# Expert tiles: both products over the full 128x128 array, and the results' maximum on ScalarE

### What does this kernel compute?

```python
b, k, d = x.shape                      # 8 x 512 tokens, d = 256, 32 experts, hidden size H = 64
x_flat = x.reshape(-1, d)
logits = x_flat @ router_w.T + router_b
routed_idx = jnp.argmax(logits, axis=-1)

def expert_mlp(w1, b1, w2, b2):        # w1: 256 x 64, w2: 64 x 256
    h = jax.nn.relu(x_flat @ w1 + b1)
    return jax.nn.relu(h @ w2 + b2)
y_all = jax.vmap(expert_mlp)(weights1, bias1, weights2, bias2)
out_flat = y_all[routed_idx, jnp.arange(n)]
...
h = h + _L1_ffn_ref(_layernorm(h, axis=-1), ...)
```

### What does the change do?

The tile `hT` gets 128 rows, cleared to zero once ahead of the loop, before its row 64 is set to one. The first product takes 128 columns of the weight block as its stationary operand rather than 64, and writes 128 PSUM rows, of which the upper 64 are not read. The second product contracts over 128 rows rather than 65; the surplus rows are zero in `hT` and in the weight block. The result's maximum with zero goes from VectorE to ScalarE, which does two of them between its load and its store.

```diff
-        yT, hT, res = sb("yT", [P, 2, EC, P]), sb("hT", [EH + 1, 2, P]), sb("res", [P, UNROLL, E])
+        yT, hT, res = sb("yT", [P, 2, EC, P]), sb("hT", [P, 2, P]), sb("res", [P, UNROLL, E])
...
-                    last = nc.tensor.matmul(g.PS[0:EH, 2 + j % 2, 0:P], w[:, j, e * EH:(e + 1) * EH], yT[:, j % 2, e],
+                    last = nc.tensor.matmul(g.PS[:, 2 + j % 2, 0:P], w[:, j, e * EH:e * EH + P], yT[:, j % 2, e],
                                             start=(e == 0), stop=(e == EC - 1))
...
-                nc.tensor.matmul(g.PS[:, 4 + j % 2, 0:E], hT[:, j % 2], w[0:EH + 1, j, EC * EH:],
+                nc.tensor.matmul(g.PS[:, 4 + j % 2, 0:E], hT[:, j % 2], w[:, j, EC * EH:],
                                  start=True, stop=True).then_inc(y_done, 1)
...
         @block.scalar
         def _(act):
+            act.sem_inc(res_ready, 2)
...
+            def result(i, s, j):
+                act.wait_ge(y_done, s + UNROLL + 1)
+                if j % 2 == 0:
+                    act.wait_ge(stored[j], i * 16 + 16)
+                nc.scalar.activation(res[:, j], g.PS[:, 4 + j % 2, 0:E], ACT.Relu).then_inc(res_ready, 1)
...
                         load(s + LEAD, (j + LEAD) % UNROLL)
+                    result(i, s, j)
+                    result(i, s + 1, j + 1)
                     store(s, j)
...
-            dve.sem_inc(res_ready, 2)
+            nc.vector.memset(hT[:], 0.0).then_inc(cleared, 1)
+            dve.wait_ge(cleared, 1)
             nc.vector.memset(hT[EH:EH + 1], 1.0).then_inc(ones_made, 1)
...
-                    dve.wait_ge(y_done, s + UNROLL + 1)
-                    if j % 2 == 0:
-                        dve.wait_ge(stored[j], i * 16 + 16)
-                    nc.vector.tensor_single_scalar(res[:, j], g.PS[:, 4 + j % 2, 0:E], 0.0, ALU.max).then_inc(res_ready, 1)
```

More of the change, by code:

```diff
@@ L2077, in expert_tiles @@
             "scattered", "ones_made", "turned", "copied", "h_done", "h_ready", "y_done", "res_ready"))
-        added, written = sem("added"), sem("written")
+        added, written, cleared = sem("added"), sem("written"), sem("cleared")
         w_in = [sem(f"w_in{j}") for j in range(UNROLL)]
```

### What did one profiled run look like?

The page is one execution under the profiler, slowest core; times in us unless marked ns, Lnnn a source line. Parts: engine busy times, 40 slices in busy tenths (PEclk is TensorE's granted clock), DMA queues, the critical chain, the costliest instruction groups (busy, mean ns, idle before and its releaser), DMA issues. The chain is left out here.

```text
span 1937.5 us, 27978 instructions
## 1 busy us (share of the span) xinstructions
PE 1297.4 (67%) x7380; PEld 708.0 (37%) x7380; DVE 1370.8 (71%) x2306; ACT 688.2 (36%) x1863; POOL 415.1 (21%) x361
## 2 busy tenths in 40 slices
PE   0015655777776999568999823599688868059980
PEld 0004433222222333235555411355345548036650
DVE  4798997777777999688888469677666664324442
ACT  0022233999993000116776824344222221000000
POOL 5251121000000000116666742000010001420006
PEclk9997686555555555599999966799888885555555
DMA  4443001111111111222222100500000000245545
GB/s 68 56 66 50 28 22 38 33 32 32 32 32 36 43 43 49 62 68 62 63 67 56 47 9 0 174 0 0 1 1 0 0 1 0 84 137 171 176 128 171
DMA packets 98270, 103.63 MB, mean 53 GB/s; under 512 B 12952, under 2 KB 94232, under 8 KB 98208
## 3 DMA queue, kind: packets, MB, share of 16 engines
q1 hardware_dynamic: 76192, 73.51, 14.2%
q0 software_dynamic: 4608, 12.59, 3.2%
q10 hardware_dynamic: 17408, 16.78, 2.8%
HBM read 68.10 MB, written 34.73 MB: 53 GB/s over the span
## 5 line engine op out<-in xcount | busy, mean ns | idle before, releaser
L856 DVE TENSOR_REDUCE neg_max<-PS 128x256 f32 (+3 forms) x512 | 386.5, 823 | 76.3 <-PE PS L808 68.5
L872 ACT ACTIVATE PS<-PS,neg_max 128x384 f32<-128x384 f32 (+3 forms) x512 | 260.5, 803 | 2.8 <-DVE neg_max L856 2.8
L872 ACT ACTIVATION_READ_ACCUMULATOR PS<-PS,neg_max x512 | 225.6, 510 | 0.0
L1267 DVE TENSOR_REDUCE m_q_max<-PS 128x4 f32<-128x512 f32 (+2 forms) x192 | 195.6, 1044 | 38.6 <-PE PS L994 33.2
L1239 ACT ACTIVATE m_probs<-PS 128x512 int8<-128x512 f32 (+1 forms) x352 | 175.0, 571 | 76.4 <-PE PS L994 72.6
L1129 POOL CAST m_steps<-m_probs 128x2048 bf16<-128x2048 int8 (+3 forms) x128 | 157.1, 1254 | 121.3 <-ACT m_probs L1239 120.1
L804 PE MATMUL PS<-sa_qk 32*128 32x384 bf16 (+3 forms) x512 | 114.3, 443 | 71.7 <-ACT PS L872 63.6
L987 PE MATMUL PS<-mq_other,mq_own 128*128 128x384 bf16 (+3 forms) x512 | 105.7, 311 | 43.2 <-DVE m_q_max L1267 31.4
L987 PE MATMUL PS<-mk_other,mk_own 128*128 128x256 bf16 (+3 forms) x512 | 117.9, 306 | 13.1 <-ACT m_probs L1239 5.0
L804 PE MATMUL PS<-sb_qk 32*128 32x256 bf16 (+3 forms) x512 | 114.5, 443 | 8.0 <-DMA sb_qk<-KT 5.5
L1106 POOL MEMSET mk_other<- 128x4096 bf16 x1 | 3.5, 3511 | 481.1 <-POOLq L879 481.1
(11 more groups left out here) (405 smaller groups left out, 2534.3 us busy)
## 6 DMA issues: line engine op xcount, KB each, us to landing
e_w<-in_L_ffn_weights SPq DMA_DIRECT2D x64, 192.0 KB, 2.6
YS<-f_zero SPq DMA_DIRECT2D x4, 2048.0 KB, 14.9
e_y<-YS ACTq DMA_DIRECT2D x32, 256.0 KB, 3.6
RS<-e_res ACTq DMA_DIRECT2D x32, 256.0 KB, 2.7
sa_qk<-QT SPq DMA_DIRECT2D x32, 128.0 KB, 2.0
sa_qk<-KT SPq DMA_DIRECT2D x32, 128.0 KB, 2.1
sb_qk<-QT SPq DMA_DIRECT2D x32, 128.0 KB, 2.0
sb_qk<-KT SPq DMA_DIRECT2D x32, 128.0 KB, 2.1
```

The source lines that it names most:

```text
L856: nc.vector.tensor_reduce(out[:, t, bass.ds(b * HG + hg, 1), h:h + 2].rearrange("p g h -> p (g h)"), g.PS[:, 2 * (u % SETS):2 * (u % SETS) ...
L872: last = nc.scalar.activation(bank, bank, ACT.Exp, bias=at(out), accum_out=at(sums))
L1267: v.tensor_reduce(out=q_max[:, half, t, hg * HG + heads[0]:hg * HG + heads[-1] + 1], in_=banks.rearrange("p b (n c) -> p b n c", c=w) if p ...
```

### How fast was the old version?

| | |
|---|---|
| time, median of 3 runs | 1935.99 us (1934.09 to 1939.11) |
| the profiled execution's own time | 1939.32 us |
| its span | 1937.5 us |
| mean granted TensorE clock | 0.718 |
| TensorE busy | 1297.4 us (67%) |
| VectorE busy | 1370.8 us (71%) |
| ScalarE busy | 688.2 us (36%) |
| second product, L2148, 128 matmuls | 77.9 us busy |
| first product, L2141, 256 matmuls | 71.5 us busy |
| transposes, L2134, 128 matmuls | 40.5 us busy |
| VectorE's copy of a turned tile, L2203 | 424 ns each |
| VectorE's bias and maximum of the hidden layer, L2208 | 343 ns each |
| VectorE's maximum of a result, L2225 | 425 ns each |
| the sparse attention | up to about 1590 us of the span |
| the router's stretch | from about 1600 us |
| the expert tiles on TensorE | 1715.0 to 1883.5 us |

### Faster or slower?

The kernel now needs 3.8% less time.

The changed kernel takes 1863.6 us (median of 4 runs, 1859.23 to 1867.26) against 1936.53 us before; the ratio is 0.9622, 95% interval 0.9593 to 0.9652, so it is 3.8% faster. The forecast was 1878 us; its range of 1860 to 1915 holds the time, near its lower end.

What follows compares the result with a forecast made beforehand. TensorE bounds the tiles before the change, DMA after it: 64 tiles at 1.65 us are 106 us, plus 4 for the start, against 168, so 1936 - 58 = 1878 us, range 1860 to 1915.

Steps and rivals of the forecast that it cites:

- the full array raises the clock: Expert tiles: two thirds of the tiles' stream, now over the full array, brings the 2.4 GHz level instead of 1.2 GHz.
- the narrow products kept the clock low: Expert tiles: products using 64 columns or 65 rows get clock 0.50; sparse attention with 128*128 operands gets 0.88.
- The edit takes no work off TensorE: Expert tiles: matmuls stream as many columns as before; only how much of the array they use differs.
- the tile halves from 2.62 to 1.31 us: Expert tiles on TensorE: the 2.4 GHz level halves the time of one tile, 2.62 to 1.31 us.
- two thirds of the stream: Expert tiles: the share of TensorE's stream that the edit puts over the full array.
- DMA then ends last: Expert tiles: 192 KB weights, 128 KB in, 128 KB out; 0.59 share of 2.62 us gives 1.55 us of all engines.
- 1.65 us a tile and 4 us for the start: Expert tiles, with some unevenness and a low-level start: 64 x 1.65 = 106 us plus 4, against 168, 58 us less.
- VectorE and ScalarE don't bind: Expert tiles: VectorE without its 425 ns maximum needs 0.77 us a tile; ScalarE's maximum and issues about as long.
- The way to miss it: Transposes and DMA waits keep tiles at 0.50 like the router: 1936 us, or 1942 through ScalarE; same 0.14, slower 0.05.

### Why was the prediction right in its cause, and off in its sizes?

- **The main cause.** The gain is TensorE's clock. Before, the tiles ran at a granted clock of 0.50 (1.2 GHz) with TensorE busy for 168.3 of 168.5 us; after, at 0.92 on average, and the tiles' stretch shrank from 168.4 to 97.7 us, which is nearly the whole gain from 1936.5 to 1863.6 us. With only the second product widened from 65 to 128 rows, which leaves the time of its matmuls at the low level at 1.02 us a tile, the clock rose to 1.00 and the stretch was 100.1 us (a single run). With the maximum moved to ScalarE alone the kernel took 1940.3 us against 1939.12, no change. The forecast that the full array raises the clock held.
- **What the Trainium skill says of it.** "TensorE: Matmul & The Clock Gate", Part 1, has the gate set by how busy TensorE has been recently, with 1.2 GHz as the idle state. By busy time alone the tiles should have run at 2.4 GHz all along; this case's trace has 50.00 of 50 us busy at 0.50, and the measurement decides: what the matmuls used of the array counted too. Part 4 of that page says that transposes don't engage the full clock. The router's stretch ahead of the tiles, which alternates transposes with products of 32 moving columns, was 38.9 of 50 us busy at 0.50; that is in line with it but doesn't show it, since the short products are as possible a cause.
- **That the narrow products kept the clock low** was taken from a comparison with the sparse attention, at 0.88 with full-size operands. The runs bear it out, but the comparison couldn't show it: the two stretches differ in more than the operands' size, and the router, with full-size operands too, stood at 0.50. The forecast also treated the two widenings as one, where either alone raised the clock. With the first product's columns alone, in a single run, it fell back more often (0.70 and 0.71 in two stretches of 10 us, the tiles 108.8 us), each time behind a wait for transfers. Why the router stays at 0.50 is open.
- **"The edit takes no work off TensorE", and the tile halves from 2.62 to 1.31 us.** This step was wrong, and the tile it gave too long. At the same low clock a tile with 128 columns takes 2.13 us, so 0.49 us of the 2.62 were a cost of the 64-column matmuls between 128-column ones, and the tile at the high clock is 1.10 us. With the second product left at 65 rows it was 2.13 us as well; with the first left at 64 columns some 1.4 us at the high clock. "TensorEngine Tiling (Array Packing)" of the Trainium skill, Key Properties, says that changing the tiling mode drains TensorE; the idle time of 0.33 us that stood before the weight load at each change of width agrees with that, if a product with 64 columns counts as another mode, which no run here tells. The price was 0.49 us a tile at the low clock and 0.3 at the high. By itself it was worth little in this kernel, since the shorter tile then waited for transfers: 97.7 us for the tiles with it, 100.1 without. The forecast also put the two products at two thirds of the stream; by time they were 2.07 of 2.62 us, which changes nothing in its sum.
- **"DMA then ends last", 1.55 us a tile.** That TensorE would then wait for transfers was right, and 1.53 us was measured, but that the two numbers agree is chance. The 1.55 us were too much for the bandwidth: they came from a DMA share of 0.59 at 176 GB/s, and where the share was 1.00 in the changed kernel the engines moved 331 GB/s, at which a tile's 448 KB take 1.39 us by estimate. And bandwidth wasn't what held the tiles at 1.53 us: the DMA share was 0.85, and TensorE waited up to 1.9 us for token loads, which landed 4.7 us after their issue instead of 3.6, with too few 1.10 us tiles in between. After three such waits the clock fell to 0.50 for a while (0.83 on average from 1750 to 1780 us). With the token loads issued two tiles sooner these waits went, the share rose to 0.92, a tile took 1.39 us and the kernel 1858.8 us. Whether bandwidth or SyncE sets that last pace is open, since SyncE, which issues the weight loads and which the forecast left out, spent 1.41 us on each of them. With later weight loads cut from 192 to 32 KB, and SyncE's reads of the expert numbers left out with them, the kernel took 1848.5 us, and tiles inside the stretch 1.14 us.
- **1.65 us a tile and 4 us for the start**, the transfers' 1.55 us with an allowance for unevenness, was too large: 110 us against 97.7 measured. This is the 12 us that make up nearly all of the distance from 1878 to 1863.6 us.
- **VectorE and ScalarE don't bind.** Right, as far as shown. With the maximum left on VectorE (7.8 of 10 us busy) the ratio was 0.966 against 0.9622; the move to ScalarE is worth some 0.4% beside the full array, and the intervals don't separate that from nothing. The move alone left the time as it was (1940.3 against 1939.12 us).
- **The way to miss it**, that transposes and waits for DMA keep the clock at 0.50, happened only in small: the clock was lower for about two tiles after each of three waits, 0.83 on average over those 30 us.

### What carries over to other kernels?

A TensorE that is busy all the time at a granted clock of 0.50 may have up to a factor of two in reserve; look at the shapes of its operands, and try padding rows with zeros or taking surplus columns where the streamed columns stay the same. Full-size operands don't assure the high clock: the router here has them and stays at 0.50. Before counting on the whole factor, work out what the transfers allow at twice the pace, how many tiles ahead each load is issued in microseconds of the faster tile, and how long the issuing engine needs for one load. Avoid single narrow-column matmuls between full-width ones, which cost 0.49 us of a 2.62 us tile here.

### What did the runs show of the hardware that was not expected?

- A 64-column product between 128-column ones costs TensorE time at an equal clock: 2.62 against 2.13 us a tile at the low level, some 1.4 against 1.10 at the high. The weight loads show it: in the kernel before, 0.33 us of idle time stood before the first one after each change of width. A 65-row product costs nothing over a 128-row one in time (1.02 us each between narrow-column products, 0.85 each beside wide ones), only in clock.
- Rows and columns that hold zeros or results nobody reads bring the clock up too: the second product's surplus rows are zero in both operands, and they alone took the tiles from 0.50 to 1.00 (all but the first few).
- Idle stretches of 1.88 to 1.94 us on TensorE were each followed by about 3 us near the low level, so a late transfer can cost more than its wait. One of 1.80 us in the same run was not, and with the second product alone widened neither was one of 1.66 us; with the first alone widened one of 1.59 us was.
- SyncE can be as slow as the transfers that it issues: reading an expert number into a register and issuing the 192 KB load took it 1.41 us a tile in the changed kernel with token loads eight tiles ahead. The register read took 0.28 us in most cases and up to 1.03 us.
